# Value matmuls placed between the third and the fourth score pair in an attention and mixture-of-experts kernel

**Profiler page.** The page is one execution under the profiler, slowest core; times in us unless marked ns, Lnnn a source line. Parts: engine busy times, 40 slices in busy tenths (PEclk is TensorE's granted clock), DMA queues, the critical chain, the costliest instruction groups (busy, mean ns, idle before and its releaser), DMA issues.

```text
span 1027.0 us, 18368 instructions
## 1 busy us (share of the span) xinstructions
PE 899.2 (88%) x5528; PEld 336.4 (33%) x5529; DVE 780.0 (76%) x1105; ACT 665.2 (65%) x1350; POOL 136.9 (13%) x263
## 2 busy tenths in 40 slices
PE   4597979999899998979999899999999879799994
PEld 2132212222222222212222222222224457577773
DVE  5697969999899898869889889899836675244444
ACT  3375867778787787857778777887887432244330
POOL 5153000000000000000000000000003247100065
PEclk9697989999999999989999999999999969899997
DMA  5734730100101011010101101000000001111114
GB/s 143 124 108 129 210 74 1 33 19 14 33 1 33 7 27 34 1 35 1 33 3 31 33 2 33 2 1 2 1 2 1 1 19 51 47 55 55 51 47 123
DMA packets 50641, 41.51 MB, mean 40 GB/s; under 512 B 8096, under 2 KB 43392, under 8 KB 50560
## 3 DMA queue, kind: packets, MB, share of 16 engines
q1 hardware_dynamic: 48512, 36.28, 14.5%
q0 software_dynamic: 2048, 4.20, 1.3%
HBM read 24.47 MB, written 15.60 MB: 39 GB/s over the span
## 4 chain that ended last, share of the span: by engine, by line
PE 56%; DVE 15%; issue 10%; POOL 6%; ACT 6%; SPq 4%; DMA 3%; DVEq 0%; ACTq 0%; POOLq 0%
PE ps L862 18%; PE ps L809 15%; DVE neg_max L1190 10%; PE ps L798 7%; PE ps L1016 5%; ACT probs L629 5%; POOL x_sorted L545 3%; POOL k_aug L552 3%; PE ps L1036 3%; SPq L385 2%; PE ps L824 2%; PE ps L747 2%; PE ps L1027 1%; PE ps L890 1%; DVE attn L1231 1%
## 5 line engine op out<-in xcount | busy, mean ns | idle before, releaser
L1190 DVE TENSOR_REDUCE neg_max<-ps 128x1 f32<-128x1024 f32 x512 | 598.8, 1219 | 81.9 <-PE ps L798 78.1
L629 ACT ACTIVATE probs<-ps 128x512 f32<-128x512 f32 x1024 | 534.4, 603 | 159.8 <-PE ps L809 156.8
L798 PE MATMUL ps<-k_aug,q_aug 48*128 48x512 bf16 x1024 | 314.2, 391 | 48.4 <-DMA k_aug<-k_parts 14.9
L809 PE MATMUL ps<-q_aug,k_aug 51*128 51x512 bf16 x1024 | 316.7, 387 | 24.1 <-ACT probs L629 16.6
L862 PE MATMUL ps<-probs,v_aug 128*32 128x512 f32 x2048 | 275.4, 610 | 0.0
L809 PEld LDWEIGHTS ps<-q_aug,k_aug 51*128 51x128 bf16 x1024 | 75.0, 94 | 283.0 <-ACT probs L629 235.7
L798 PEld LDWEIGHTS ps<-k_aug,q_aug 48*128 48x128 bf16 x1024 | 71.1, 94 | 168.9 <-DVE neg_max L1190 149.2
L1405 DVE TENSOR_TENSOR probs<-probs,ps 128x352 f32<-128x352 f32 x71 | 36.9, 522 | 94.0 <-ACT probs L685 94.0
L1016 PE MATMUL ps<-w,probs 128*128 (+1 forms) x284 | 102.1, 485 | 0.6 <-ACT probs L690 0.6
L481 POOL COPY v_aug<-v_tok 128x64 f32 (+1 forms) x64 | 12.4, 236 | 621.6 <-PE ps L862 611.8
L685 ACT ACTIVATE probs<-ps 128x352 f32<-128x352 f32 x71 | 33.0, 464 | 83.9 <-PE ps L1016 83.9
(11 more groups left out here) (134 smaller groups left out, 429.7 us busy)
## 6 DMA issues: line engine op xcount, KB each, us to landing
q_parts<-probs SPq DMA_DIRECT2D x24, 128.0 KB, 2.3
k_parts<-probs SPq DMA_DIRECT2D x24, 128.0 KB, 2.3
q_aug<-q_parts SPq DMA_DIRECT2D x32, 96.0 KB
k_aug<-k_parts SPq DMA_DIRECT2D x32, 96.0 KB
w<-L_ffn_w_eDF SPq DMA_DIRECT2D x2, 1408.0 KB, 8.3
x_sorted<-zeros SPq DMA_DIRECT2D x39, 64.0 KB, 1.7
probs<-x_sorted SPq DMA_DIRECT2D x39, 64.0 KB, 1.8
y_sorted<-probs SPq DMA_DIRECT2D x39, 64.0 KB, 1.6
```

The costliest lines, as they stand in the source:

```text
L629: act.activation(probs[:, n % 2, HEAD_ORDER[j], :], ps[:, st_bank(n * HG + j), :], ACT.Exp).then_inc(exp_done, 1)
L798: mm = pe.matmul(ps[:, tr_bank(w) + half, :], q_aug[rows, g % NG, pair, t * P:(t + 1) * P], k_aug[rows, g % NG, pair, half * CH:(half + 1) ...
L809: pe.matmul(ps[:, st_bank(n % (NG * STEPS) * HG + place), :], k_aug[rows, g % NG, pair, t * P:(t + 1) * P], q_aug[rows, g % NG, pair, half ...
L1190: dve.tensor_reduce(neg_max[:, w // UNITS % 2, u:u + 1], ps[:, tr_bank(w):tr_bank(w) + 2, :], mybir.AxisListType.XY, ALU.max, negate=True) ...
```

**Old kernel.**

| | before |
|---|---|
| median of three runs (lowest, highest) | 1030.05 us (1027.31, 1032.78) |
| profiled execution | 1028.95 us, span 1027.0 us |
| TensorE busy | 899.2 us, 88% |
| VectorE busy | 780.0 us, 76% |
| ScalarE busy | 665.2 us, 65% |
| granted TensorE clock, mean | 0.958 |
| stretch 110 to 800 us: PE, VectorE, ScalarE busy | 632.42, 588.11, 532.98 of 690.00 us |

**Reference program.**

```python
q = (x @ w_q.T).reshape(b, s, 16, 8).transpose(0, 2, 1, 3)    # k, v alike
scores = jnp.einsum('bhqd,bhkd->bhqk', q, k) / jnp.sqrt(8.0)
attn = jax.nn.softmax(scores, axis=-1)
out = jnp.einsum('bhqk,bhkd->bhqd', attn, v)
...
x = x + attention(layernorm(x))
x = x + ffn(layernorm(x))        # 8 routed experts, top 1, and a shared expert
```

**Modification.** In a step that isn't borrowed, in all batches but the last, `values` is issued ahead of the fourth T matmul, and not at the end of the step. Its waits (four exponentials of the step, and the copied accumulator in the first step of a half) come with it. Borrowed steps and the last batch keep the order.

```diff
                     for kind, j in (OWN_ORDER, BORROWED_ORDER)[borrowed]:
+                        if not borrowed and not last and (kind, j) == ("T", 3):
+                            values(b, first, n)
                         if last and g == NG - 1 and (kind, j) == ("T", 2):
 
                             finish_rows_beside(s)
...
                             score_half(b, w, half)
-                    values(b, first, n)
+                    if borrowed or last:
+                        values(b, first, n)
```

**Predicted.** VectorE's two maxima per step were taken to set the pace; the change would close a slower loop. Steps within, into and out of changed runs summed to 7.3 us a group, 88 us in 12 groups: 1118 us, range 1085 to 1140.

**After the run.** Slower: a run takes 8.6% more time than it did.

The changed kernel took 1115.13 us (median of 4 runs, 1113.69 to 1121.29), against 1030.03 us before (median of 4 runs): a ratio of 1.0856, 95% interval 1.082 to 1.0892. The profiled execution took 1116.11 us, with a span of 1114.2 us.

A forecast was written before the change was run, and what follows sets the result against it.

The forecast's parts named there:

- the loop that the new place closes: In changed steps of the first three batches: value pass, S3, odd maximum, next S2, next pass; 2.98 us in place of 2.39.
- VectorE sets the pace: In the attention steps of the first three batches before the change: two maxima per step, value passes 2.39 us apart.
- the term from the start of the maximum to S2: Within the loop: the odd maximum 1.18 us, then about 0.07 until the next step's S2.
- the ten transitions of a group from one changed step to the next: Of a group's 16 steps: eight gain 0.59 us, two gain 0.31; 5.3 us a group.
- the two with the accumulator copy: Two changed-to-changed steps a group holding the accumulator copy: about 2.67 us before the change, gaining 0.31 each.
- The steps into a borrowed one: Three a group, where normalisation or kept maxima follow the odd maximum: 0.9 us each, 2.7 us a group.
- The steps out of one: Three a group, leading out of a borrowed step: they get back 0.2 us each.
- The way to another end: Pass fills the exponential wait before T3, S2 wait has slack: about 1020 us; chances 0.03 faster, 0.03 within 0.5%.

**Why the prediction was right.**

T2 and T3 are the last two transposed score matmuls of a step, and S2 and S3 the two halves of its odd unit of plain scores.

**The cause of the slowdown is the loop that the new place closes.** The value pass (1.00 us to the next matmul), S3 behind it, the odd unit's maximum (1.23 us), S2 of the next step, which overwrites the same banks and waits for that maximum, and the next pass behind S2: none can start before the one ahead of it. A changed step after a changed step takes 3.05 us; it took 2.39 when VectorE's two maxima set the pace. With only S3 behind the pass and T3 ahead of it the kernel took 1120.4 us, all of the slowdown. With only T3 behind it, it took 1056.8. With the odd maximum 0.54 us shorter (it left out half of each odd unit's scores) the step was 0.52 us shorter.

**VectorE bound the steps before.** The prediction said that VectorE sets the pace, with two maxima a step, and this held: ten maxima ran back to back in 12.01 us, the work of VectorE hardly changed (598.8 to 602.3 us), and its idle time ahead of the maxima grew by 86.8 us, against 87.2 of the span.

**The loop's size.** Forecast 2.98 us, measured 3.05. The largest part of the 0.07 us is the term from the start of the maximum to S2: 1.18 + 0.07 forecast, 1.28 measured. The 1.18 was half of the 2.36 us that two maxima take back to back; one alone takes 1.23, as the second of two starts before the first has ended (at 430.22, 1.14 us behind the first). S2 started 0.05 us after the end. So the ten transitions of a group from one changed step to the next lost more than the 5.3 us forecast: the eight plain ones 0.66 each, and the two with the accumulator copy 0.38 each, since they took 2.67 before; 6.0 us.

**The steps into a borrowed one.** Forecast 0.9 us each for three. Before the normalisation it was 0.90 and 1.03 in the group that was read, and the reciprocal started 2.60 us after the pass where 2.61 was forecast. Ahead of the transpose of the maxima it was 0.35 only (3.81 us in place of 3.46), so that term was too large by 0.55 us a group. In the kernel before, the splitting of the maxima into their three rows already stood ahead of that step's two maxima on VectorE (437.95 to 438.80 us): the odd one started 1.22 us after the value pass, where it was 0.42 in an ordinary step. In the kernel after it was 1.57, the same 0.35 more.

**The steps out of one** gave back 0.22, 0.35 and 0.22 us (3.04 before; 2.82, 2.69 and 2.82 after); forecast 0.2 each.

**The sum.** The forecast's terms, 5.3 + 2.7 - 0.6, make 7.4 us a group; it went on with 7.3. The measured terms make 6.0 + 2.3 - 0.8 = 7.5. From the first value pass of a group to that of the next, ten of the twelve groups grew by 7.3 to 7.9 us, but the first by 3.8 only and the eighth, at the turn from the second batch to the third, by 6.6: together 86.0 us of the 87.2 that the span grew. In the first group of the kernel before, the T matmuls of the next group waited for the DMA that brings them the maxima:

```profile
140.05 0.61 PE L809 MATMUL ps<-q_aug,k_aug 51*128 51x512 bf16 x1 [4.14 <-DMA q_aug<-max_parts]
...
141.88 1.93 PE L862 MATMUL ps<-probs,v_aug 128*32 128x512 f32 x8
```

That step took 7.04 us from pass to pass, and the next one 3.48. TensorE had been ready for the T matmuls at 135.91. The changed kernel came to them at 145.19 and didn't wait, and both steps took 3.05 us. The forecast charged that group like the others. What makes the eighth group differ was not followed and stays open. The medians differ by 85.1 us, where 88 were forecast. This closeness is partly luck: the loop's term was 0.7 us a group too small, the steps into a borrowed one were 0.4 too large, those out of one gave back 0.2 more, and the first and the eighth group together lost 4.6 us less than two others.

**The way to another end** that the prediction named was that the pass fills the wait for the exponential ahead of T3. It did not pay: the pass did have its last input 0.98 us before it started (T2, released by the same exponential, ran at 429.70, the pass at 430.68), but S2, ahead of it in the queue, waited for VectorE. The Trainium skill, "PSUM — Partial Sum Buffer", section "Engine vs sequencer instructions", says that matmuls start and complete in program order; the trace agrees, by those 0.98 us. The Trainium skill, "Perfetto Trace Analysis", section "Optimization Strategy", says to look for the gaps on the engine that should be saturated, and that the same gap coming back can be a sign of too little buffer space. The 0.70 us before each odd maximum is such a gap. Here the buffers are the same as before, where there was none, and the order alone made it.

**The other places have a price too.** With the pass ahead of the third pair (T2 and S2) it splits no unit, yet the kernel took 1056.5 us: two exponentials then lie between one pass and the next, and the step takes 2.56 us. The kernel before keeps its pass behind all of the next step's T matmuls and both units, and a step takes 2.39 us.

**What to carry to other kernels.**

Before an in-order engine's work is moved into a wait, follow what stands just behind it: if it completes a buffer whose reader must finish before something ahead of the next round's work, the moved work and the reader become one loop. Add up that loop from the rows and compare it with the present step; do it for every engine that hands a buffer back, as the place that opened VectorE's loop here closed a smaller one through ScalarE. A wait that is filled is worth something only if its engine sets the pace.

**What the hardware showed besides.**

Halving the columns of the maximum, 1024 to 512, took it from 1.23 to 0.69 us (both standing alone), so about 0.15 us of each doesn't shrink with the columns: 2 x 0.69 - 1.23. This is an estimate, which takes the rest to be proportional to them.

After the 4.14 us in which TensorE waited for the DMA, until 140.05 us in the kernel before, its granted clock was 0.50 from 140 to 144 us, the lower of its two levels (1.2 GHz), and the value pass at 141.88 took 1.93 us where the others take 1.06. So such a wait costs more than its own length.
